# Context attention by halves of the heads, and expert results scattered to token order

**Profiler page.** One profiled execution on the slowest core, in us unless ns is written; L12 is line 12 of the kernel. 1 busy time (PEld: TensorE's weight loads), 2 busy tenths in 40 slices (PEclk: granted clock), 3 DMA queues, 4 the chain that ended last, 5 costly groups with the idle time before them and its releaser, 6 DMA issues. The chain is left out here.

```text
span 4078.5 us, 41019 instructions
## 1 busy us (share of the span) xinstructions
PE 3017.4 (74%) x14054; PEld 1775.1 (44%) x14054; DVE 2092.9 (51%) x3702; ACT 1485.4 (36%) x2034; POOL 1015.0 (25%) x593
## 2 busy tenths in 40 slices
PE   3999999999974577199567699998279520059979
PEld 1555555455534444189444333333279410024344
DVE  3655555565513354277454588776267444731270
ACT  2344444444433223256233255555156210012240
POOL 1355556565632211300311100000411312001100
PEclk7899999999986789599789699999589765579999
DMA  2000000000003300256100000000156224110050
GB/s 88 5 6 1 5 5 5 1 4 5 2 1 120 96 11 1 90 191 226 52 11 1 11 4 5 2 3 2 55 204 220 80 24 52 9 26 31 27 201 21
DMA packets 94303, 194.15 MB, mean 48 GB/s; under 512 B 30937, under 2 KB 67417, under 8 KB 86090
## 3 DMA queue, kind: packets, MB, share of 16 engines
q1 hardware_dynamic: 74730, 83.01, 7.6%
q0 software_dynamic: 16464, 103.18, 7.5%
q10 hardware_dynamic: 2960, 6.03, 0.4%
HBM read 149.16 MB, written 42.76 MB: 47 GB/s over the span
## 5 line engine op out<-in xcount | busy, mean ns | idle before, releaser
L602 POOL TENSOR_TENSOR A_key_sums<-A_key_sums,A_probs 128x1024 f32<-128x1024 f32 (+1 forms) x224 | 526.8, 2370 | 227.0 <-ACT A_probs L495 227.0
L495 ACT ACTIVATE A_probs<-A_banks 128x512 f32<-128x512 f32 (+1 forms) x576 | 329.4, 597 | 389.5 <-PE A_banks L415 387.1
L545 DVE TENSOR_REDUCE A_part_max<-A_banks 128x1 f32<-128x367 f32 x768 | 354.0, 530 | 156.9 <-PE A_banks L336 155.5
L1750 DVE TENSOR_REDUCE F_part_max<-F_banks 128x1 f32<-128x512 f32 x512 | 325.0, 683 | 59.6 <-PE F_banks L1603 56.8
L1696 ACT ACTIVATE F_probs<-F_banks 128x1024 f32<-128x1024 f32 x256 | 248.1, 1022 | 237.9 <-PE F_banks L1649 237.7
L364 PE MATMUL A_banks<-A_probs,A_v_tok 128*64 128x512 f32 x1152 | 278.7, 605 | 0.0
L413 PE MATMUL A_banks<-A_q_one,A_k_one 128*128 128x512 f32 (+1 forms) x576 | 258.3, 448 | 26.2 <-ACT A_probs L495 23.1
L336 PE MATMUL A_banks<-A_k_one,A_q_one 128*128 128x368 f32 x768 | 230.0, 382 | 6.8 <-ACT A_v_tok L475 6.4
L2064 PE MATMUL G_banks<-G_path,G_ctx_rows 77*128 77x512 f32 x16 | 14.0, 1071 | 293.9 <-DMA G_ctx_rows<-in_G_ctx_rows 293.9
L415 PE MATMUL A_banks<-A_q_two,A_k_two 128*128 128x512 f32 (+1 forms) x576 | 228.2, 396 | 0.0
L167 POOL TENSOR_SCALAR F_r<-F_r,F_ln_w 128x512 f32<-128x512 f32 x16 | 28.8, 1813 | 660.5 <-DVE F_r L132 660.5
(11 more groups left out here) (536 smaller groups left out, 6330.1 us busy)
## 6 DMA issues: line engine op xcount, KB each, us to landing
H_w<-in_H_w SPq DMA_DIRECT2D x11, 1024.0 KB, 4.8
moe_in<-A_zeros ACTq DMA_DIRECT2D x1, 5888.0 KB, 17.3
D_tile_in<-moe_in SPq DMA_DIRECT2D x23, 256.0 KB, 5.3
moe_out<-D_z SPq DMA_DIRECT2D x23, 256.0 KB, 4.9
F_tile_in<-moe_in SPq DMA_DIRECT2D x23, 256.0 KB, 5.2
moe_out<-F_z SPq DMA_DIRECT2D x23, 256.0 KB, 4.9
H_phi<-in_H_w SPq DMA_DIRECT2D x5, 1024.0 KB, 4.7
B_tile_in<-moe_in SPq DMA_DIRECT2D x15, 256.0 KB, 2.9
```

The lines of the kernel that those rows point to most:

```text
L495: act.activation(probs[0:kw, j, kt % RING, blk * BLK:(blk + 1) * BLK], ps[0:kw, half % 3, :], ACT.Exp, scale=1.0 / 8.0).then_inc(s["exp_re ...
L545: dve.tensor_reduce(part_max[:, i // 3, i % 3:i % 3 + 1], ps[:, MAX_BANKS[i % 3], 0:PIECE], AX.X, ALU.max).then_inc(s["piece_max"], 1)
L602: pool.tensor_tensor(key_sums[0:kw, j, :], before, probs[0:kw, j, kt % RING, :], ALU.add).then_inc(s["summed"], 1)
L1750: op = dve.tensor_reduce(part_max[:, maximum_at(hd, qt), kb:kb + 1], bank, AX.X, ALU.max)
```

**Starting point.**

| | us |
|---|---|
| median of three runs | 4073.38 |
| profiled execution, own time | 4080.33 |
| its span in the trace | 4078.5 |
| TensorE busy | 3017.4 (74%) |
| VectorE busy | 2092.9 (51%) |
| ScalarE busy | 1485.4 (36%) |
| GpSimd busy | 1015.0 (25%) |
| a load of 1,024 KB by SyncE, issue to landing (median) | 4.8 |
| granted TensorE clock, 1740 to 1971 us (loop of D) | 0.97 |
| granted TensorE clock, 1971 to 2023 us (end of D) | 0.53 |

**Computes.**

```python
# C, E: attention of every token over the 77 context rows, 16 heads of 16
q, k, v = y @ Wq.T + bq, ctx @ Wk.T + bk, ctx @ Wv.T + bv
x = x + softmax(q k^T / 4) v @ Wo.T + bo
# B: best of 8 experts; D: Sinkhorn gates, best two; F: best two, softmax of their logits
for token: out = sum over chosen e of gate[e] * (act(y @ W1[e]) * (y @ W3[e])) @ W2[e]   # B: one matrix in, no product, gate 1
x = x + out
```

**Modification.** Expert layers: a token's row in DRAM carries one (B) or five (D, F) more numbers, from which VectorE works out, tile by tile, where each result row belongs; GpSimd scatters result rows to token order inside the loop; the weights are applied as a result leaves PSUM; at the end SyncE loads rows in token order, and TensorE turns and adds them. Each layer has its own zeroed array: ScalarE clears B's, as before, and SyncE clears D's and F's in latent attention. Context attention takes scores, maxima and differences by halves of the heads, and its last block uses four banks.

```diff
 # latent_attention, SyncE
             pair_of_units(0, None, slice(1, 2))
+            zero_rows(sp, t["scratch_D_in"], zeros, slots_zeroed)
             with sp.Fori(1, HP - 1) as hp:
...
             pair_of_units(HP - 1, slice(HP - 1, HP), None)
-            sp.wait_ge(slots_zeroed, 16)
+            zero_rows(sp, t["scratch_F_in"], zeros, slots_zeroed)
+            sp.wait_ge(slots_zeroed, 16 * len(MOE_CHOICES))
 # moe, SyncE
...
-                sp.dma_start(rows_of(made_dram, i), z[:, i % ZS]).then_inc(z_stored[i % ZS], 16)
...
+            for g in range(NBLK):
+                if g >= GATHERS:
+                    sp.wait_ge(s["back_ps"], g - GATHERS + 1)
+                for k in range(K):
+                    at = ((g % GATHERS) * K + k) * BT
+                    sp.dma_start(taken[:, at:at + BT, :], from_tokens(g, k)).then_inc(back_loaded[g], 16)
 # moe, GpSimd
+            def store(i):
+                pool.wait_ge(s["z_ready"], i + 1)
+                pool.wait_ge(s["dest_ready"], i + 1)
+                for h in range(H):
+                    pool.indirect_dma_start(out=made_dram, in_=z[:, i % ZS, h, :], in_offset=None,
+                                            out_offset=bass.IndirectOffsetOnAxis(ap=dest_of[:, i, h:h + 1], axis=0))\
+                        .then_inc(z_stored[i % ZS], 16)
...
                 fetch(i)
-            for n in range(ZS):
-                pool.wait_ge(z_stored[n], stored_count(n))
...
-                        pool.indirect_dma_start(out=taken[:, at, :], out_offset=None, in_=made_dram, ...
+                if i >= RAWS:
+                    store(i - RAWS)
+            for i in range(SLOTS - RAWS, SLOTS):
+                store(i)
 # moe, TensorE, after the last tile
-                        mm = pe.transpose(ps[:, 1 + C * (g % 2) + c, n * P:(n + 1) * P],
-                                          taken[:, ((g % GATHERS) * BT + n) * K, c * P:(c + 1) * P], consts["ident"][:, :])
+                        for k in range(K):
+                            at = ((g % GATHERS) * K + k) * BT + n
+                            mm = pe.matmul(ps[:, 1 + C * (g % 2) + c, n * P:(n + 1) * P], taken[:, at, c * P:(c + 1) * P],
+                                           consts["ident"][:, :], start=k == 0, stop=k == K - 1)
 # moe, VectorE: routing
+            for k in range(K):
+                to = y_tok[:, :, D] if K == 1 else rowv[:, 5 + k, :]
+                step(dve.scalar_tensor_tensor(out=to, ...
+            if K == 2:
+                step(dve.tensor_copy(y_tok[:, :, FIRST_EXPERT], rowv[:, 7, :]))
+                for k, (to_first, to_other) in ...:
+                    step(dve.tensor_tensor(y_tok[:, :, D + 1 + k], to_first, to_other, ALU.subtract))
+                    step(dve.tensor_copy(y_tok[:, :, D + 3 + k], to_other))
             dve.tensor_copy(slot_of[:, :], slot_f[:, :]).then_inc(s["slots_ready"], 1)
 # moe, VectorE: each tile
+            def find_rows(i):
+                dve.wait_ge(tile_loaded[i % LOADS], 16 * (i // LOADS + 1))
+                rows = tile_in[:, i % LOADS]
+                if K == 1:
+                    own = rows[:, :, D]
+                else:
+                    dve.tensor_scalar(choice[:, i], rows[:, :, FIRST_EXPERT:FIRST_EXPERT + 1], group_expert[:, i:i + 1], None,
+                                      ALU.is_equal).then_inc(s["chosen"], 1)
+                    dve.wait_ge(s["chosen"], i + 1)
+                    dve.tensor_tensor(route[:, i], rows[:, :, SWAP], choice[:, i].broadcast_to([P, H, 2]),
+                                      ALU.mult).then_inc(s["swapped"], 1)
+                    dve.wait_ge(s["swapped"], i + 1)
+                    dve.tensor_tensor(route[:, i], route[:, i], rows[:, :, OTHER], ALU.add).then_inc(s["routed"], 1)
+                    dve.wait_ge(s["routed"], i + 1)
+                    own = route[:, i, :, 0]
+                dve.scalar_tensor_tensor(out=dest_of[:, i, :], in0=own, scalar=float(K * T), in1=slot_c[:, i, :],
+                                         op0=ALU.add, op1=ALU.add).then_inc(s["dest_ready"], 1)
             def lo(i):
+                find_rows(i)
...
-                    dve.tensor_copy(z[:, i % ZS], bank).then_inc(s["z_ready"], 1)
+                    left = dve.tensor_tensor(z[:, i % ZS], bank, route[:, i, :, 1:2].broadcast_to([P, H, D]), ALU.mult)
 # context_attention, TensorE (scores)
-                    if n:
-                        pe.wait_ge(s["diff_ready"], n)
-                    for i in range(2 * C):
...
+                    for g in range(C):
+                        if n:
+                            pe.wait_ge(s["diff_ready"], C * (n - 1) + g + 1)
+                        for a in range(2):
...
 # context_attention, VectorE
+                    for g in range(C):
+                        dve.wait_ge(s["score_ps"], C * n + g + 1)
+                        banks = ps[:, 2 * g:2 * g + 2, 0:HALF].rearrange("p a (h k) -> p a h k", k=CTX)
+                        dve.tensor_reduce(top[:, n % 2, 2 * g:2 * g + 2], banks, AX.X, ALU.max).then_inc(s["top_ready"], 1)
+                    for g in range(C):
...
+                        if n >= 2:
+                            dve.wait_ge(s["exp_ready"], n - 1)
+                        dve.wait_ge(s["top_ready"], C * n + g + 1)
+                        dve.tensor_tensor(heads_of(diff, n)[:, 2 * g:2 * g + 2], banks,
+                                          top[:, n % 2, 2 * g:2 * g + 2].unsqueeze(3).broadcast_to(by_half),
+                                          ALU.subtract).then_inc(s["diff_ready"], 1)
```

More of the change, by code:

```diff
@@ L26, with slots_of, zero_rows @@
 SLOT = 256
-SLOTS_MAX = (2 * T + E * (SLOT - 1)) // SLOT
+MOE_CHOICES = {"B": 1, "D": 2, "F": 2}
+ROUTE = {1: 1, 2: 5}
+def slots_of(choices):
+    return (choices * T + E * (SLOT - 1)) // SLOT
+SLOTS_MAX = slots_of(2)
+def zero_rows(engine, cells, zeros, zeroed):
+    flat = cells.rearrange("(p r) d -> p (r d)", p=P)
+    run = max(n for n in range(1, BLK + 1) if flat.shape[1] % n == 0)
+    cells = flat.rearrange("p (k n) -> p k n", n=run)
+    engine.dma_start(cells, zeros[:, 0:run].unsqueeze(1).broadcast_to(list(cells.shape))).then_inc(zeroed, 16)
 class Scope:
@@ L181, in wait, with latent_attention @@
         engine.wait_ge(semaphore, value)
-def latent_attention(nc, consts, x, a, ctx_n, w_qkv, w_o, slots_zeroed):
+def latent_attention(nc, consts, x, a, ctx_n, w_qkv, w_o, t, zeros, slots_zeroed):
     HP = 8
@@ L616, in chain, with top_experts @@
     return step
-def top_experts(dve, step, order, score, left, index, keep, first, onehots, tops):
+def top_experts(dve, step, order, score, left, index, keep, firsts, onehots, tops):
     wide = [P, TILES, E]
@@ L627, in top_experts @@
         step(dve.tensor_tensor(index[:, :, :], index[:, :, :], order[:, :].unsqueeze(1).broadcast_to(wide), ALU.mult))
-        step(dve.tensor_reduce(first, index[:, :, :], AX.X, ALU.max))
-        step(dve.tensor_tensor(hot, index[:, :, :], first.unsqueeze(2).broadcast_to(wide), ALU.is_equal))
+        step(dve.tensor_reduce(firsts[k], index[:, :, :], AX.X, ALU.max))
+        step(dve.tensor_tensor(hot, index[:, :, :], firsts[k].unsqueeze(2).broadcast_to(wide), ALU.is_equal))
         if k + 1 < len(onehots):
@@ L642, in moe @@
     N = E * KT
-    SLOTS = (K * T + E * (SLOT - 1)) // SLOT
+    SLOTS, XC = slots_of(K), ROUTE[K]
+    DW = D + XC
+    FIRST_EXPERT, SWAP, OTHER = D, slice(D + 1, D + 3), slice(D + 3, D + 5)
     MOST = T // SLOT
@@ L660, in moe @@
     wide = [P, TILES, E]
-    slots_dram, made_dram = t["scratch_moe_in"][0:SLOTS * SLOT, :], t["scratch_moe_out"][0:SLOTS * SLOT, :]
+    slots_dram, made_dram = t[f"scratch_{name}_in"], t[f"scratch_{name}_out"]
     with ExitStack() as stack:
@@ L668, in moe @@
         steps_c, tiles_c, part_c = sc.sb("steps_c", [P, MOST]), sc.sb("tiles_c", [P, SLOTS]), sc.sb("part_c", [P, 1])
+        token_c, slot_c = sc.sb("token_c", [P, TILES]), sc.sb("slot_c", [P, SLOTS, H])
         small = [(router_w[:, :, :], t[f"{name}_router_w"]), (order[:, :], t["c_order"]), (tri[:, :], t["c_before"]),
+                 (token_c[:, :], t["c_token"]), (slot_c[:, :, :], t["c_slot"][:, 0:SLOTS * H].rearrange("p (i h) -> p i h", h=H)),
                  (steps_c[:, :], t["c_slots"][:, 0:MOST]), (tiles_c[:, :], t["c_tiles"][:, 0:SLOTS]), (part_c[:, :], t["c_part"])]
@@ L681, in moe @@
         hot = sc.sb("hot", [P, E, K, TILES])
-        rowv = sc.sb("rowv", [P, 8, TILES])
+        rowv = sc.sb("rowv", [P, 10, TILES])
         colv = sc.sb("colv", [P, 5, G])
@@ L693, in moe @@
         slot_of = sc.sb("slot_of", [P, KT], U32)
-        y_tok = sc.sb("y_tok", [P, TILES, D])
+        group_expert = sc.sb("group_expert", [P, SLOTS])
+        choice = sc.sb("choice", [P, SLOTS, H, 1])
+        route = sc.sb("route", [P, SLOTS, H, 2])
+        dest_of = sc.sb("dest_of", [P, SLOTS, H], U32)
+        y_tok = sc.sb("y_tok", [P, TILES, DW])
         raw = sc.sb("raw", [P, RAWS, ROW])
```

(96 more changed lines are left out.)

**Outcome.** Faster: a run takes 1.6% less time than it did.

After the change the kernel takes 4012.36 us, the median of four runs (3996.87 to 4015.19), beside 4072.74 us before: a ratio of 0.9843, 95% interval 0.9816 to 0.9870, or about 60 us saved. The profiled execution took 4010.63 us, its span is 4008.8 us. The two profiles lie 69.7 us apart, 9 us more than the medians; 5.3 us of that is in latent attention (A), whose length also differs between kernels that leave it unchanged (1181.6 to 1187.2 us).

A forecast was written before the change was run, and what follows sets the result against it. One number was taken to decide each of three kinds of stage: expert-layer ends, expert loops, context attention. Ends 30 plus attentions 14, minus loops 14 and routing with small loads 6, gave 24 us saved: 4049 us, range 4022 to 4068.

The forecast's parts named there:

- the ends: Ends of the expert layers, last copy of z to last add: 14 us saved in D, as much in F, 2 in B.
- the tile loops: Expert loops of D and F: four chained small VectorE operations cost TensorE 0.3 to 0.35 us a tile, 14 us lost.
- the attentions: Context attention, C and E: earlier maxima, scores started sooner and unshared last banks save 7 us a layer, 14 in all.
- routing and small loads: Expert layers B, D and F: seven small steps before the scatter and two more small loads cost about 6 us.
- the clears: Two clears of zeroed arrays beside long units of latent attention: no effect on the time.
- The way to the other side: Tile loops lose the new chain's full 0.8 us (37 us), last blocks stay at low clock: near 4082 us; slower, chance 0.08.

**Why the prediction had the direction and missed the size.**

**Main cause.** At the end of each expert layer GpSimd issued 16 (B) or 32 (D, F) gathers 1.25 us apart, 40 us in D and F, and all else there waited for them. With SyncE loading 512 KB at a time instead (which brings rows of other tokens), and nothing else changed, the kernel took 4019.51 us beside 4074.53: 55.0 us saved, the end of D down from 51.5 to 29.2 us. In the change as made, the ends of B, D and F fell by 4.9, 21.5 and 21.3 us. The expert part alone saved 39.8 us and the attention part alone 24.8; joined they saved 60.4 (4012.36 us; ratio 0.9843, 0.9816 to 0.9870). The forecast was 24 us saved, 4049 us, with a range down to 4022. It had the main cause; one step was wrong in kind (the tile loops), two sizes were too small (the ends and the attentions), and the norms behind the ends were left out. All four lie to the same side, routing to the other.

| Saved, us | forecast | between the two profiles, 69.7 apart |
|---|---|---|
| ends of B, D and F | 30 | 47.7 |
| tile loops of D and F | -14 | -0.4 |
| routing and small loads | -6 | -11.2 |
| attentions C and E | 14 | 20.8 |
| norms behind B, D and F | not named | 7.5 |
| latent attention | 0 | 5.3 (not the change's, see the clears) |
| all else together | 0 | -0.9 |

**The step that was wrong in kind: the tile loops.** The forecast charged D and F 0.3 to 0.35 us a tile, 14 us, for four chained small operations on VectorE, because VectorE idled 0.46 us ahead of w_lo (the low half of the split weights). The loops did not get longer: 231.5 and 231.8 us in D, 231.5 and 231.6 in F, and inside them a tile took 9.65 instead of 9.62 us. The four took 0.73 us, and y_lo and what follows it came that much later; but ScalarE had idled 0.76 us at the same place, so its split of the weights still began 0.26 us after TensorE had begun the next product (1885.24 to 1885.50; before, 1892.72 to 1892.98). w_lo began 1.45 us after that product began instead of 1.35: VectorE's idle time, and the overlap of neighbouring operations on it, took up all but 0.1. TensorE waited 0.41 instead of 0.29 us for w_lo, yet the pace of the loop grew by only 0.03 us a tile. That this was slack and not a free engine is shown by four more such operations: a tile then took 10.45 us, longer by all of their 0.79 us, and the loops grew by 15.5 and 16.0 us.

**The step that was furthest off in size: the ends, 14 us a layer forecast, 21.5 measured.** The estimate of 35 to 41 us took a block on TensorE at 7 us for at least the first blocks. The doubling of instructions per fp32 product was right (128 recorded where there had been 32), but TensorE began at 1965.1 us, the granted clock was 0.50 up to 1967, 0.80 from 1967 to 1971 and 1.00 from then on; two blocks took 9.0 us and the next two 7.4. Landing took 4.0 us where 5 had been counted; the first load took 5.9, within its 5 to 7. Over the whole end the clock was 0.53 before, where TensorE was busy 7.9 of 51.6 us, and 0.83 after, where it was busy 16.5 of 30.0. The Trainium skill, page "TensorE: Matmul & The Clock Gate", section "Part 1: The HAM clock gate", has two levels of clock, set by how busy the array has recently been. The trace agrees: the clock was higher where TensorE was busy for the larger share. Products now stand where transposes stood, and no run here separates that from the amount of work; but in the routing of D before the change a row of 32 transposes, begun at 1639.0 us, ended with the clock at 1.00 (0.50 up to 1642.8). In B, 2 us were forecast and 4.9 measured; B as a whole took 218.1 instead of 218.5 us, as its routing and loop took the rest back.

**Not forecast: the norm behind each expert layer.** With the same instructions it took 18.4 us where it had taken 20.9 to 21.0, 7.5 us in the three places. Behind D the clock was 0.96 in it instead of 0.83, as the end of D had already brought it up. In the six profiles of this case, each of the nine norms behind ends of fp32 products took 18.4 us, and each of the nine behind ends of transposes 20.0 to 21.2. With plain loads and transposes, TensorE stayed at 0.52 in the end of D and the norm behind it took 21.2 us. So part of what more TensorE work cost at the end came back in the next stage. The setup behind the norm is less regular: with the attentions alone changed, norm and setup of E together took 55.7 us behind the old end of D, near the 55.3 of the whole change, so only the norm itself carries this reading.

**Attentions, 7 us a layer forecast, 11.2 (C) and 9.6 (E) measured.** The last block gave 2.2 us (20.9 to 18.7 from the last normalizing to the last add) and the steps 4.8, 7 us together, which is the forecast; this split is read from the profiles, as halves and banks were not run apart. Left out was the start: from the first scores to the first normalizing C went from 16.6 to 12.4 us and E from 16.6 to 14.1. The second tile's scores begin 1.4 us sooner, since VectorE no longer waits there for all four products of the scores. The clock gives the difference between C and E: it rose 12.1 us after the first scores in both before, 5.0 us in C and 9.5 in E after, and the second scores, 4.47 us before, took 2.34 in C and 4.03 in E. So half of C's 4.2 us at the start is the clock. With the attentions alone changed C and E took the same 123.3 and 125.0 us, so the gain does not depend on the changed expert layers.

**Routing and small loads, 6 us forecast.** Right in kind and too small: from the norm's start to the first tile turned, B took 3.9 us more and D 3.3, and F 4.0 more from the end of its norm's products. The change also pays for its last scatters: 4.8 us (B) and 4.0 (D) from the last copy of z to the first load, where stores in slot order left 2.2. This and TensorE's doubled products are what getting the right rows in place costs, and the expert part (39.8) saves less than plain loads alone (55.0).

**The clears, nothing forecast.** Latent attention took 5.3 us less in the profile after. That is not the clears: with the expert part and its clears alone the kernel spent 1187.1 us up to the end of that stage, as before (1187.2), and with the attentions alone changed, clears as before, 1182.6.

**The way to the other side**, loops losing the whole chain and blocks at the low clock throughout, did not occur in either half.

**What to carry to other kernels.**

Where many small indirect transfers stand at the end of a stage, price them by their pace on the engine that issues them; scattering inside a loop, under other work, to an order that a few large loads can read takes them off the end, even if it adds work to every tile. A delay put into a loop must use up the idle time of every engine on its way before it counts: sum the slack along the chain, not at one row, and then measure how far the next delay goes. For a stage that leaves TensorE mostly idle, count its matmuls at both clock levels, and the stage behind it as well: here more work at the end of a layer made the norm behind it 2.5 us shorter.

The Trainium skill, page "DMA: Bandwidth & Descriptors", section "SWDGE vs HWDGE vs iDMA", says that transfers issued by GpSimd have their descriptors computed by software and those of SyncE by hardware. The pace in the traces fits that: a gather of 128 rows every 1.25 us before, so 10 us for the 1 MB of a block, and 1 MB in two loads at hand 5.9 us after the first was issued in the changed kernel.

**What the runs showed of the hardware that was not expected.**

Clearing 3,855 KB in runs of 257 numbers took 22.4 us from issue to landing after the change, where 5,888 KB in runs of 512 numbers had taken 17.3 us before, both issued by ScalarE at the start of latent attention. The clears of SyncE, 6,003 KB in runs of 414 numbers, took 26.7 and 26.8 us. In the two other profiles with these clears they took 20.1 and 20.2 us (runs of 257) and 23.9 to 25.1 (runs of 414), so the order holds while the figures move by some 3 us; in the two other profiles with the old clear it took 17.3 each time. Whether the length of the runs alone makes this was not tried. The stage beside them was no longer for them: 1187.1 us up to its end with the expert part and its clears alone, 1187.2 before.
